# A padded, transposed input laid out tile by tile, loads and instructions placed at other points of their queues, and the second bias added by GpSimd instead of by accumulating transfers

### What does this kernel compute?

```python
def cond(y, zX, zY, zR):                       # y: (8, 1024, 512), one zX, zY, zR per batch
    px = jnp.pad(y, ((0, 0), (0, 0), (1, 1)), mode='reflect')
    lap_x = px[:, :, :-2] - 2.0 * y + px[:, :, 2:]
    py = jnp.pad(y, ((0, 0), (1, 1), (0, 0)), mode='reflect')
    lap_y = py[:, :-2, :] - 2.0 * y + py[:, 2:, :]
    return zX * lap_x + zY * lap_y + zR * y * (1.0 - y)

def ffn(x, W1, b1, W2, b2, scale):             # W1: (2048, 512), W2: (512, 2048)
    lt = x[:, 1:17, :]
    even, odd = lt[:, ::2, :], lt[:, 1::2, :]
    m1 = (even[:, :4, :, None] * odd[:, :4, None, :]).reshape(B, H, D)
    m2 = (even[:, 4:, :, None] * odd[:, 4:, None, :]).reshape(B, D, H)
    h = einsum('bsd,hd->bsh', x, W1) + scale * einsum('bsd,bhd->bsh', x, m1) + b1
    h = gelu(h, approximate=False)
    return einsum('bsh,oh->bso', h, W2) + scale * einsum('bsh,boh->bso', h, m2) + b2

out = x + ffn(cond(x, ...), W1, b1, W2, b2, scale)      # float32
```

### Which lines change?

The padded transpose of `x` is laid out in memory tile by tile, so a stencil load reads 780 consecutive numbers for each partition where it read six rows of 130; the small scalar load reads its own array `xs`. A second scratch array `EQ` holds the rows that `EB2` reads, in the order in which they are read. At the start the load of `N` goes to ScalarE's queue, first of all, and the first stencil load to SyncE's. In half 0 the odd `W2s` tiles are folded 7.5 plan units later (a unit is 0.2267 us) and loaded 2.5 units earlier (two odd tiles folded in the half 1 before are loaded 10 units earlier, and folded where they were), and one `gl` subtraction is placed 4.6 units later. The stores of the last step are placed later in SyncE's queue. `b2` is loaded once a batch into the half of `Ts` that is free between the batch's last top block and the next batch's first, and four GpSimd additions for each half take the place of one accumulating transfer of 1024 KB.

```diff
-    SP, DP = S + 2, D + 2
     EP = nc.dram_tensor("ep_scratch", (B * 8, D), f32, kind="Internal").ap()
+    EQ = nc.dram_tensor("eq_scratch", (4, B * 2, 4 * 128), f32, kind="Internal").ap()
     UV = nc.dram_tensor("uv_scratch", (NI, 2, 128, 512), f32, kind="Internal").ap()
...
-        k_N = d_N.dma(sp, us(0.3), [(N, bass.AP(x.tensor, 0, [[S * D, 8], [2 * D, 8], [D, 3], [1, D]]))])
+        k_N = d_N.dma(act, us(0.0), [(N, bass.AP(x.tensor, 0, [[S * D, 8], [2 * D, 8], [D, 3], [1, D]]))])
...
-        k_ep = d_ep.dma(sp, us(11.0), [(EP[:, :], N[:, 0, :])], m_ep)
+        k_ep = d_ep.dma(sp, us(11.0), [(EP[:, :], N[:, 0, :]), (bass.AP(
+            EQ.tensor, 0, [[128, 64], [8192, 4], [1, 128]]), N[:, 0, :])], m_ep)
...
             k = d_xs.dma(sp, when - 80 if b else us(1.4),
-                         [(XS[:, :, :], bass.AP(xT.tensor, b * DP * SP + 1, [[4 * SP, 128], [SP, 6], [1, 18]]))],
+                         [(XS[:, :, :].rearrange("p r s -> p (r s)"), xs[b])],
                          scal.at(b - 1))
...
-                load = us((0.3, 0.5, 0.4, 0.6, 1.6, 1.7, 1.8, 1.5)[n])
+                load = us((0.05, 0.5, 0.4, 0.6, 1.6, 1.7, 1.8, 1.5)[n])
...
-            kx = d_x[s].dma(act if b == 0 and n < 3 else sp, load, [(x_, bass.AP(
-                xT.tensor, b * DP * SP + 128 * n, [[4 * SP, 128], [SP, 6], [1, 130]]))], *free_x)
+            kx = d_x[s].dma(act if b == 0 and n in (1, 2) else sp, load, [(x_.rearrange("p r s -> p (r s)"), xT[b, n])], *free_x)
...
             m = pool.put(w[3], lambda e: e.tensor_tensor(
                 Ts[:, 0:4:2, :], R1[:, f, 0:1, :].broadcast_to([128, 2, 256]), R1[:, f, 1:3, :], ALU.subtract),
-                k, stT.at(*past), loT.at(*past), m_ep)
+                k, stT.at(*past), loT.at(*past), m_ep,
+                *([ldX.at(b - 1, 1, t) for t in range(4)] if i == 0 else []))
...
-            return (T + 28, T + 42, T + 47) if n % 2 else (T + 12.5, T + 22.5, T + 27)
+            return (T + 35.5, T + 42, T + 47.5) if n % 2 else (T + 12.5, T + 22.5, T + 27)
...
             if n % 4 == 0:
                 k_e2[b, jk] = d_e2.dma(sp, when - 28, [(
-                    EB2[:, :, :], bass.AP(EP.tensor, (8 * b + 4) * D + jk * 128, [[0, 128], [D, 4], [1, 128]]))],
+                    EB2[:, :, :].rearrange("p a q -> p (a q)"), EQ[jk, 2 * b + 1:2 * b + 2, :].broadcast_to([128, 512]))],
                     k_ep, w2fold.at(*past))
             past2 = (b, n - 2) if n > 1 else (b - 1, 14 + n)
-            kd = d_w[s].dma(sp, when - (31 if n % 2 else 38), [(W2s[:, s, :], w2[k])], w2lo.at(*past2))
+            kd = d_w[s].dma(sp, when - (41 if n % 2 else 38), [(W2s[:, s, :], w2[k])], w2lo.at(*past2))
...
-            gelu(b, 0, i, 0, Y, (T + 24, T + 30.5, T + 37), c11.at(b, i))
+            gelu(b, 0, i, 0, Y, (T + 24, T + 30.5, T + 41.6), c11.at(b, i))
             gelu(b, 0, i, 1, X, (T + 55, T + 58, T + 64), p3.at(b, i))
...
                     ev[b, h, t] = dve.put(w + 3 * t + 3, lambda e, t=t: e.tensor_tensor(
-                        xr[:, t, :], po[t][:, :], xr[:, t, :], ALU.add), m, ldX.at(b, h))
-                    stO[b, h, t] = d_o[t].dma(sp, w + 3 * t + 6, [(
+                        xr[:, t, :], po[t][:, :], xr[:, t, :], ALU.add), m, ldX.at(b, h, t))
+                    stO[b, h, t] = d_o[t].dma(sp, w + t + (19 if h_next == 0 else 16), [(
                         out[b, 512 * h + 128 * t:512 * h + 128 * t + 128, :], xr[:, t, :])], ev.at(b, h, t))
+
+        b2t, k_b2 = Ts[:, 0:2, :].rearrange("p a q -> p (a q)"), {}
...
         def load_x(b, h):
             when = t0(b, 1, 0) + 100 if h else t0(b, 0, 5) + 20
...
-            ldX[b, h] = d_xa.dma(pool, when + (50 if h else 62), [(xr[:, :, :], bass.AP(b2.tensor, 0, [[0, 128], [0, 4], [1, D]]))],
-                                 k, accum_op=ALU.add)
+            T = t0(b, 1, 0)
+            if h == 0:
+                k_b2[b] = d_b2.dma(sp, T - 73, [(b2t, bass.AP(b2.tensor, 0, [[0, 128], [1, D]]))], loT.at(b, 7),
+                                   *[ldX.at(b - 1, 1, t) for t in range(4)])
+            for t in range(4):
+                ldX[b, h, t] = pool.put(T + (165 if h else -45) + 7 * t, lambda e, t=t: e.tensor_tensor(
+                    xr[:, t, :], xr[:, t, :], b2t, ALU.add), k, k_b2[b])
...
     xT = _np.pad(x.transpose(0, 2, 1), ((0, 0), (1, 1), (1, 1)), mode="reflect")
+    xT = xT[:, 4 * _np.arange(128)[:, None] + _np.arange(6)]
+    xs = xT[:, :, :, 1:19].reshape(8, 128, 108)
+    xT = xT[:, :, :, 128 * _np.arange(8)[:, None] + _np.arange(130)].transpose(0, 3, 1, 2, 4).reshape(8, 8, 128, 780)
```

More of the change, by code:

```diff
@@ L3, with adaln_ffn_kernel @@
 from contextlib import ExitStack
-def adaln_ffn_kernel(nc: bass.Bass, xT, x, z, w1, b1, w2, b2, scale, out):
+def adaln_ffn_kernel(nc: bass.Bass, xT, xs, x, z, w1, b1, w2, b2, scale, out):
     f32 = mybir.dt.float32
@@ L134, in adaln_ffn_kernel @@
         d_w = [Slot(f"d_w{i}") for i in range(2)]
-        d_xr, d_xa = Slot("d_xr"), Slot("d_xa")
+        d_xr, d_b2 = Slot("d_xr"), Slot("d_b2")
         d_o = [Slot(f"d_o{t}") for t in range(4)]
@@ L595, in _ @@
             dve.run(e)
-_INS = ["xT", "x", "z", "w1", "b1", "w2", "b2", "scale"]
+_INS = ["xT", "xs", "x", "z", "w1", "b1", "w2", "b2", "scale"]
 def kernel(x, condB_zX, condB_zY, condB_zR, L0_ffn_W1, L0_ffn_b1, L0_ffn_W2, L0_ffn_b2, L0_ffn_scale):
@@ L612 @@
     xT = _np.pad(x.transpose(0, 2, 1), ((0, 0), (1, 1), (1, 1)), mode="reflect")
+    xT = xT[:, 4 * _np.arange(128)[:, None] + _np.arange(6)]
+    xs = xT[:, :, :, 1:19].reshape(8, 128, 108)
+    xT = xT[:, :, :, 128 * _np.arange(8)[:, None] + _np.arange(130)].transpose(0, 3, 1, 2, 4).reshape(8, 8, 128, 780)
     data = {
-        "xT": xT, "x": x, "z": _np.stack([condB_zX, condB_zY, condB_zR], axis=1),
+        "xT": xT, "xs": xs, "x": x, "z": _np.stack([condB_zX, condB_zY, condB_zR], axis=1),
         "w1": w1, "b1": L0_ffn_b1, "w2": w2, "b2": L0_ffn_b2, "scale": _np.asarray(L0_ffn_scale).reshape(1),
```

### What does the profiler show before the change?

How to read it: one execution, slowest core, us unless ns; L and a number is a source line. 1 busy time by engine, 2 the same in 40 slices (tenths; PEclk the granted TensorE clock), 3 DMA queues, 4 the chain that set the end, 5 groups by cost and what they waited for, 6 DMA issues and landing times.

```text
span 1394.2 us, 17103 instructions
## 1 busy us (share of the span) xinstructions
PE 1350.5 (97%) x5834; PEld 1095.5 (79%) x5834; DVE 1072.7 (77%) x1681; ACT 808.9 (58%) x1406; POOL 443.8 (32%) x403
## 2 busy tenths in 40 slices
PE   7699999999999999999999999999999999999999
PEld 3488788788877788788887888877888788888887
DVE  5899878967899578995789957997688967775343
ACT  3576456754666456664566645775456655566432
POOL 4355133430354313451135501454033430133100
PEclk9899999999999999999999999999999999999999
DMA  6679587875878668776777768687587775777561
GB/s 128 152 182 230 179 229 197 184 193 178 220 194 199 188 194 194 212 192 168 220 187 208 204 187 208 172 217 184 167 230 195 187 192 189 187 200 185 146 196 53
DMA packets 192535, 262.43 MB, mean 188 GB/s; under 512 B 20416, under 2 KB 94016, under 8 KB 192448
## 3 DMA queue, kind: packets, MB, share of 16 engines
q1 hardware_dynamic: 172432, 209.82, 50.4%
q0 software_dynamic: 17664, 50.34, 20.3%
q10 hardware_dynamic: 2352, 1.20, 0.5%
HBM read 194.06 MB, written 67.24 MB: 187 GB/s over the span
## 4 chain that ended last, share of the span: by engine, by line
PE 61%; DVE 19%; DMA 11%; issue 3%; ACT 2%; SPq 0%; POOL 0%; DVEq 0%
PE po L444 12%; PE po L446 12%; PE po L445 12%; DMA W2s<-in_w_dram 10%; PE ph L427 9%; PE ph L431 9%; PE ph L429 9%; DVE W2s L412 7%; DVE W2l L419 2%; DVE y L286 1%; DVE yl L298 1%; DVE W1l L373 1%; DVE xr L520 1%; DVE y L287 1%; DVE W1l L370 1%
## 5 line engine op out<-in xcount | busy, mean ns | idle before, releaser
L444 PE MATMUL po<-W2h,gh 128*128 128x512 f32 x1024 | 400.2, 391 | 1.7 <-DVE gl L462 1.4
L446 PE MATMUL po<-W2h,gl 128*128 128x512 f32 x1024 | 399.4, 390 | 0.0
L445 PE MATMUL po<-W2l,gh 128*128 128x512 f32 x1024 | 399.4, 390 | 0.0
L427 PE MATMUL ph<-yh,W1h 128*128 128x512 f32 x896 | 353.7, 395 | 31.6 <-ACT UVs L473 20.6
L431 PE MATMUL ph<-yh,W1l 128*128 128x512 f32 x896 | 350.5, 391 | 0.0
L429 PE MATMUL ph<-yl,W1h 128*128 128x512 f32 x896 | 350.4, 391 | 0.0
L462 DVE TENSOR_TENSOR gl<-ph,gh 128x512 fp32r<-128x512 f32 x256 | 175.4, 685 | 180.1 <-ACT gh L460 179.8
L457 ACT ACTIVATE ph<-ph,b1t 128x512 f32<-128x512 f32 x256 | 167.1, 653 | 167.5 <-PE ph L431 63.2
L412 DVE SCALAR_TENSOR_TENSOR W2s<-EB,SC,W2s 128x128 f32<-128x128 f32 x512 | 214.4, 476 | 29.0 <-DMA W2s<-in_w_dram 29.0
L427 PEld LDWEIGHTS ph<-yh,W1h 128*128 128x128 f32 x896 | 168.8, 188 | 78.6 <-ACT UVs L473 20.5
L444 PEld LDWEIGHTS po<-W2h,gh 128*128 128x128 f32 x1024 | 192.7, 188 | 43.9 <-DVE gl L462 3.4
(11 more groups left out here) (85 smaller groups left out, 1280.0 us busy)
## 6 DMA issues: line engine op xcount, KB each, us to landing
R<-in_w_dram POOLq DMA_DIRECT2D x64, 512.0 KB, 9.2
W2s<-in_w_dram SPq DMA_DIRECT2D x128, 256.0 KB, 6.0
uv_scratch<-UVs SPq DMA_DIRECT2D x128, 256.0 KB, 4.3
UVs<-uv_scratch SPq DMA_DIRECT2D x128, 256.0 KB, 4.5
X<-in_xT_dram SPq DMA_DIRECT2D x56, 390.0 KB, 7.2
td_scratch<-Ts SPq DMA_DIRECT2D x64, 256.0 KB, 5.8
xr<-in_x_dram SPq DMA_DIRECT2D x16, 1024.0 KB, 7.3
xr<-in_b_dram POOLq DMA_DIRECT2D x16, 1024.0 KB, 10.6
```

The source lines that it names most:

```text
L427: e.matmul(bank[:, :], W1h[:, f, blk, wc], yh[:, s, c, :], start=first and c == 0, stop=False, skip_group_check=not first)
L444: e.matmul(po[t][:, :], gh[:, late, st], W2h[:, k, :], start=first, stop=False)
L445: e.matmul(po[t][:, :], gh[:, late, st], W2l[:, k, :], start=False, stop=False)
L446: mm = e.matmul(po[t][:, :], gl[:, late, st], W2h[:, k, :], start=False, stop=last)
```

### How fast was the old version?

| what | value |
| --- | --- |
| median of three executions | 1395.82 us |
| the profiled execution | 1395.97 us, span 1394.2 us |
| PE busy | 1350.5 us (97%) |
| VectorE, ScalarE, GpSimd busy | 1072.7, 808.9, 443.8 us |
| VectorE busy in 0-20, 20-40, 40-60 us | 7.29, 18.51, 19.02 us |
| PE busy in 40-60, 60-140, 380-460, 1260-1340 us | 9.18, 80.00, 76.82, 80.00 us |
| all transfers | 262.43 MB, mean 188 GB/s |
| queue of transfers issued by GpSimd (q0) | 50.34 MB, 20.3% of the transfer engines' time |

### What was predicted before the run?

TensorE was taken to bound the kernel from 70 us on, VectorE before. The start's 3 us and the waits' 3.5 us, with the bias at nothing net, gave 1395.8 - 3 - 3.5 = 1389.3 us; predicted 1389, range 1379 to 1395.5 us.

### What happened to the run time?

Run time went down by 1.6%.

The changed kernel takes 1373.62 us (median of four, 1373.56 to 1373.91) against 1396.28 us of the kernel before on the same chip: ratio 0.984, 95% interval 0.9823 to 0.9857.

What follows compares the result with a forecast made beforehand.

Steps and rivals of the forecast that it cites:

- What bounds the kernel: Whole kernel: TensorE sets the time from 70 us on, waiting only some 20 us; before that VectorE binds.
- The start, counted as 3 us: Start: N no longer lands last, the scalars still bind, and the chain behind them moves up, saving 3 us.
- the cap: Start: the chain behind the scalars can move up by at most about 13.85 - 10.13 = 3.7 us.
- a risk of the new additions: GpSimd bias additions may stretch VectorE and hold GpSimd's queue, giving about 1402 us; slower by over 0.2% had chance 0.10.
- The waits, counted as 3.5 of 14.8 us: Half 0: ScalarE stands behind VectorE less often, saving 3.5 of TensorE's 14.8 us waits for ScalarE's first PSUM copy.
- an offset to the bias: Stencil loads of 7.2 us: lighter memory traffic helps them, so the bias additions are charged nothing net.
- The bias, counted as nothing net: Both halves: 64 GpSimd additions, 99 us, replace 16 transfers of 1024 KB and run beside VectorE at no net cost.

### Why was the prediction wrong?

**The cause of the 22.7 us.** Mainly two things, of about 7 and 13 us. First, the start: N, the rows from which the batches' own weights are made, is loaded first of all on ScalarE's queue, and the first stencil tile went to SyncE's queue in exchange; the block product that waits in the first step starts at 42.07 us instead of 49.62. With only those first loads put back the kernel took 1379.65 us instead of 1373.62, 6.0 us more, and that product started at 48.97 us. Second, the steady part: before, W2 tiles came later than VectorE was ready to fold them, VectorE held up ScalarE, and ScalarE's copy held up TensorE by up to 1.9 us at a time; TensorE's waits after 70 us fell from 20.3 to 8.1 us. Either of two edits goes most of the way, loading the odd tiles further ahead of a later fold, or loading the stencil tiles in rows of 3120 bytes instead of 520: with both put back the kernel took 1387.64 us, 14.0 us more, with TensorE's waits at 21.2 us, while put back alone they cost 6.1 us (waits 10.9 us) and 3.0 us (waits 10.4 us). In the one profiled execution of the kernel with the order put back, 3.7 us of the loss lay at the start. The new planned times put into the kernel before, and nothing else, took it from 1395.74 to 1383.03 us. By the times of these kernels the first loads are worth 6.0 us, order and stencil loads together 14.0, and the additions of the bias -2.4; some 4.5 us belong to the parts not tried alone (the second scratch array, the scalar load, the places of the stores) or to an interplay, and stay open.

**What bounds the kernel: right.** The prediction named TensorE from 70 us on, with waits of some 20 us, and VectorE before that. The time was won in just these places.

**The start, counted as 3 us: mis-sized.** The step that failed was the cap: the chain was said to move up by at most 13.85 - 10.13 = 3.7 us, the gap between the landing of the scalars and of N. VectorE began on N only 1.3 us sooner (at 12.53 instead of 13.85 us), well inside that cap, but the block product at the end of the chain started 7.55 us sooner, as durations changed too: two fused operations took 1.41 and 1.65 us instead of 2.64 each, and a third 0.75 instead of 3.77. Nor does an earlier landing do it alone: with the stencil loads put back to rows of 520 bytes VectorE began on N at 9.63 us, and the product started at 42.54 us. The prediction had that very row, 3.77 against 0.75 us for the same operation, and used it only as a risk of the new additions, not as 3 us that an earlier start could give back. These 3 us hang on a few tenths of a microsecond: in the four traces where the operation took 3.8 us, GpSimd issued a transfer 0.10 to 0.12 us before it began, and in the four where it took 0.75 us, the changed kernel among them, GpSimd issued it 0.16 us or more after it began. In all three traces with N late the operation was long. With N early it was short in four of five, and long in the profiled execution of the kernel that had only the order of half 0 put back. So this part of the gain is partly luck; nobody had placed the two to miss each other.

By the Trainium skill, page "SBUF — State Buffer", section "Who interferes with whom", a VectorE instruction with two inputs in SBUF contends with a GpSimd instruction that reads SBUF, as its second input comes by an interface that the two share. The trace agrees as far as it goes: all three operations have two SBUF inputs, GpSimd's stencil additions ran beside them, and with N late again they took 2.63, 2.63 and 3.76 us.

**The waits, counted as 3.5 of 14.8 us: mis-sized.** That ScalarE would stand behind VectorE less often was right, but its size, a quarter of TensorE's waits for ScalarE's first copy, was a guess. These waits fell from 14.8 to 2.3 us, and all of TensorE's waits after 70 us by 12.2 us. The new order gives the load of an odd tile 10 plan units more before its fold, 10 x 0.2267 = 2.27 us, where VectorE's 26 waits for W2 tiles came to 29.0 us and were 3.0 us at the longest. With the order alone changed VectorE's waits fell to 16.0 us and TensorE's from 20.3 to 11.6 us; the rest needed the faster loads. These did more by themselves: with the old order put back and the long rows kept, VectorE did not wait for W2 tiles at all, and TensorE waited 10.9 us. The order also did what the prediction did not look for: a VectorE stencil operation that runs 56 times fell from 1515 to 795 ns on average with the order alone, 40.3 us of VectorE in all. Which of the two, the lead or the shorter operations, carries how much is not shown.

The prediction also treated the faster transfers as no more than an offset to the bias. The stencil tiles landed in 3.9 us instead of 7.2 and the W2 tiles in 4.4 instead of 6.0; with the rows of 520 bytes put back alone it was 6.6 and 5.9 us, and VectorE's waits for W2 tiles were 12.2 us instead of 0.4. It was the longer rows that did it and not the missing accumulating transfers: with these put back the tiles still landed in 3.9 and 4.4 us. The Trainium skill, page "DMA: Bandwidth & Descriptors", section "Specifications", gives 512 bytes as the least transfer for line rate; here rows of 520 bytes were well behind rows of 3120 bytes in the same traffic, and the measurement decides.

**The bias, counted as nothing net: a small miss the other way.** The additions take 91.2 us of GpSimd (99 us forecast, at 1.45 instead of 1.55 us each), and the bias put back to accumulating transfers made the kernel about 2 us faster (1371.17 instead of 1373.62 us). In half 1 a VectorE subtraction with both inputs in SBUF took 804 ns beside the additions and 715 ns without them, while an addition with one input in PSUM took 695 and 698 ns. By the Trainium skill, page "SBUF — State Buffer", in the same section, a VectorE instruction with at most one SBUF input, outside its two-port modes, does not contend with GpSimd. The trace agrees. So of the parts that were tried alone, these additions were the only loss, and the 16 transfers that they replaced had cost the kernel less.

**The range.** Its low end of 1379 us allowed 17 us where 22.7 were won: it held one of the two terms at full size, but not both.

### What carries over to other kernels?

When an engine in the middle of the chain waits often and briefly for loads, set the lead that a new plan gives against its waits before a fraction is guessed: here 2.27 us more lead, against waits of at most 3.0 us, went with a fall from 29.0 to 16.0 us, and faster loads took the rest. Expect that a second edit against the same waits adds little to the first. A row whose duration differs fivefold from its twin is worth as much as a wait: ask what ran beside it and whether the change moves the two apart. Judge a bundle by putting parts back singly and then in pairs, since two parts that each look cheap (6.1 and 3.0 us) were together worth 14.0. And look whether a difference in one trace lies where the edit is: 3.7 us of the first of these lay at a place that it does not touch.

### What did the runs show of the hardware that was not expected?

- VectorE's fused operation at line 288 took 0.75 us or 3.77 us in executions whose program at that place was the same (begun at 22.72 us in the changed kernel, at 22.80 us with the order of half 0 put back). GpSimd issued a transfer at 22.88 us in the first and at 22.70 us in the second, and ran two additions behind it; the long operation ended at 26.57 us, 0.57 us after the second addition. The block product that waits in the first step came at 45.80 instead of 42.07 us. The latter kernel's times spread over 4.7 us (1377.68 to 1382.34), the changed kernel's over 0.35 us. Whether that operation makes the spread was not tried.
- The start has stretches at the lower of TensorE's two clock levels in every trace looked at here. The granted clock was 0.66 over 40 to 60 us in the changed kernel; before it was 0.82 there and 0.98 in the two stretches of 80 us behind, and either comes to 6.8 us of clock not granted. From 40 us on the earlier start neither saved nor cost clock in sum.
- The same 390 KB of a stencil tile landed in 3.9 us as 3120 bytes a partition and in 6.6 us as six rows of 520, and the 256 KB of W2 tiles beside them, unchanged themselves, in 4.4 and 5.9 us.
